# A gated cross-attention block with a quantised MLP: other PSUM banks for keys and activations, statistics over pairs, single tiles in a new order

## What was changed

- Keys no longer pass through bank_T: their projection goes in turn through the four bank_H banks, and all projected keys stay in SBUF. The projection of a group waits for the copy out of the same bank four groups before.
- The quantised activations are transposed in bank_T; the order of bank_T's users is kept by waits on the copy before. Hidden chunks take the four bank_H banks in turn; the last group's chunks 0 and 1 go to bank_A and bank_S, and its output to bank_T.
- One bn_stats reads a pair of tiles interleaved, so that its two halves are the two tiles' statistics; bn_aggr is gone.
- The fold has one VectorE operation less, and each result has a semaphore of its own.
- Normalising and quantising go by single tiles: normalising 11 tiles on POOL and 21 on DVE (28 and 4 before), quantising 18 on POOL and 14 on DVE (30 and 2 before). ReLU takes 26 chunks on ACT and 10 on DVE (27 and 9 before).
- Scores, row maxima, exponentials, transposed probabilities, attention and residuals go by pairs; each hidden chunk, each output chunk and the base of the output are stages of their own. All numbers in DUE are new.
- One of the four fills of the hidden buffers stays on DVE (two before); the others follow later on POOL. TensorE's opening has 25 matmuls on zeros in place of 30, and 41 further ones in five places of the early order (ahead of, between and behind the folds, then around the first attention).

The diff, cut to its core:

```diff
+HBYTES_DVE = 1
 TILES = [2, 4, 4, 4, 4, 4, 4, 4, 2]
-ROOTS = [((1, 0),), ((1, 1),), ((1, 2),), ((1, 3),), ((1, 4),), ((1, 5),), ((2, 0),), ((1, 6),), ((2, 1),), ((2, 2),), ((1, 7),), ((2, 3),), ((2, 4),), ((1, 8),), ((2, 5),), ((2, 6),), ((2, 7),), ((2, 8),)]
-RING = 4
-XN_ON_POOL = [2, 3, 4, 4, 4, 4, 3, 2, 2]
-XQ_ON_POOL = [2, 3, 4, 4, 4, 4, 4, 4, 1]
-RELU_ON_ACT = [3, 4, 3, 3, 2, 3, 3, 3, 3]
-HBYTES_DVE = 2
-LOADS = ['a', 'x0', 'm k0', 'x1', 'k1 v0', 'x2', 'k2 x3', 'w', 'v1 x4 k3', 'x5 v2', 'k4 x6 v3', 'k5 x7 v4',
- 'k6 x8 v5', 'k7 v6', 'k8 v7 v8']
+ROOTS = [((1, 0),), ((1, 1),), ((1, 2),), ((2, 0),), ((2, 1),), ((1, 3),), ((2, 2),), ((1, 4),), ((2, 3),), ((1,
+    5),), ((2, 4),), ((1, 6),), ((2, 5),), ((1, 7),), ((2, 6),), ((1, 8),), ((2, 7),), ((2, 8),)]
+XN = 'PVVVVPVVVVVPVVVVVPPPVPPPVVVVPVVP'
+XQ = 'PPVPPPPVPVVVPVVVVPPPPVPVPVVPPPVP'
+RELU = ['VVVA', 'AAAA', 'AAAA', 'VAAA', 'AVAA', 'AAVA', 'VVAA', 'AAAV', 'AVAA']
+KEYS_IN_H = 9
+MLP_BANKS = 4
+XQ_BANK = 'T'
+LOADS = ['a', 'x0', 'm k0', 'x1', 'k1 v0', 'x2', 'k2 x3', 'w', 'v1 x4 k3', 'x5 v2', 'k4 x6 v3',
+         'k5 x7 v4', 'k6 x8 v5', 'k7 v6', 'k8 v7 v8']
 ACT_LOADS = [0]
-OPENING = 30
-FILLERS = []
+OPENING = 25
+FILLERS = [3, 16, 6, 11, 5]
...
+        def x_pair(p):
+            g = GROUP[p]
+            return fed(f"x{g}", HALF[p] * 2 * D, 2 * D).rearrange("p (t d) -> p d t", t=2)
...
-        def norm(n):
-            return sb(f"st{n}", [P, B, 6]), sb(f"mv{n}", [P, B, 2]), sb(f"nm{n}", [P, B])
-        st1, mv1, nm1 = norm(1)
-        st2, mv2, nm2 = norm(2)
+        st1, st2 = sb("st1", [P, 3 * B]), sb("st2", [P, 3 * B])
+        nm1, nm2 = sb("nm1", [P, B]), sb("nm2", [P, B])
+        def mean_of(st, t):
+            return st[:, 3 * t + 1:3 * t + 2]
...
-        kpT = ring("kpT", [D, TG * K])
-        sc = ring("sc", [P, TG, K])
-        pr = ring("pr", [P, TG, K])
+        PR_RING = 2 * RING
+        sc = ring("sc", [P, 2, K], n=PR_RING)
+        pr = ring("pr", [P, 2, K], n=PR_RING)
...
+        KEY_BANKS = [bank_H[0], bank_Q if MLP_BANKS < C else bank_H[3], bank_H[1], bank_H[2]]
         def bank_of_keys(g):
-            return bank_H[0] if g == 0 else bank_T
-        xqT_ps = bank_H[0][:, 0:N // 2].bitcast(BF16)
+            return KEY_BANKS[g % C] if g < KEYS_IN_H else bank_T
+        def keys_before(bank):
+            return max(g for g in range(KEYS_IN_H) if KEY_BANKS[g % C] is bank) + 1
+        bank_xq = {"T": bank_T, "H0": bank_H[0], "Q": bank_Q}[XQ_BANK]
+        xqT_ps = bank_xq[:, 0:N // 2].bitcast(BF16)
+        def turn(c, g):
+            return C * g + c if g < LAST else C * g + c - 2
+        def hidden_ps(c, g):
+            bank = (bank_A, bank_S)[c] if g == LAST and c < 2 else bank_H[turn(c, g) % MLP_BANKS]
+            return bank[:, 0:TILES[g] * D]
+        def out_ps(g):
+            return (bank_O if g < LAST else bank_T)[:, 0:TILES[g] * D]
...
+            def constants():
+                nc.gpsimd.memset(ones[:, :], 1.0).then_inc(consts, 1)
+                nc.gpsimd.memset(units_h[:, :], BASE_UNIT).then_inc(consts, 1)
+                nc.gpsimd.memset(sixteen_h[:, :], 0.0).then_inc(bases, 1)
+                nc.gpsimd.memset(less_base[:, :], 0.0).then_inc(bases, 1)
+                pool.wait_ge(bases, 2)
+                nc.gpsimd.memset(sixteen_h[:, 0::32], ACT_SCALE / BASE_UNIT).then_inc(bases, 1)
+                nc.gpsimd.memset(less_base[:, 0::32], -BYTE_BASE / BASE_UNIT).then_inc(bases, 1)
+            def fill_bytes():
+                for i in range(HBYTES_DVE, RING):
+                    nc.gpsimd.memset(h16[i][:, :].bitcast(F32), BYTE_PAIR).then_inc(bytes_pool, 1)
...
+            def wait_bank_T():
+                if in_T:
+                    pe.wait_ge(*in_T[-1])
...
             def fold_mm2():
-                pe.wait_ge(fold_cp, 4)
+                pe.wait_ge(wc2_up, 1)
                 nc.tensor.matmul(bank_H[2][:, 0:D], Wc[:, :], Wc2[:, :], start=True, stop=True).then_inc(fold_mm, 1)
+                pe.wait_ge(bc_up, 1)
                 nc.tensor.matmul(bank_H[1][:, 2 * D:2 * D + 1], Wc2[:, :], bc[:, :], start=True, stop=True).then_inc(fold_mm, 1)
...
             def project_keys(g):
                 if g == 0:
-                    pe.wait_ge(fold_cp, 5)
-                else:
-                    pe.wait_ge(xT_out, g)
+                    pe.wait_ge(mk_up, 1)
+                if g >= KEYS_IN_H:
+                    wait_bank_T()
+                    in_T.append((kp_out, g + 1))
+                elif g >= C:
+                    pe.wait_ge(kp_out, g - C + 1)
+                elif bank_of_keys(g) is bank_H[1]:
+                    pe.wait_ge(wk_up, 1)
                 wait_block(pe, f"k{g}")
                 nc.tensor.matmul(bank_of_keys(g)[:, cols(g, K)], Mk[:, :], fed(f"k{g}"),
                                  start=True, stop=True).then_inc(kp_ready, 1)
             def transpose_x(g):
                 if g == 0:
                     pe.wait_ge(ident_up, 1)
-                else:
-                    pe.wait_ge(kp_out, g + 1)
-                for j in range(TILES[g]):
-                    if j < XN_POOL[g]:
-                        pe.wait_ge(xn_pool, XN_POOL.before(g) + j + 1)
-                    else:
-                        pe.wait_ge(xn_dve, XN_DVE.before(g) + j - XN_POOL[g] + 1)
-                    mm = nc.tensor.transpose(bank_T[:, tile(j)], xn[g % RING][:, tile(j)], ident[:, :])
+                wait_bank_T()
+                in_T.append((xT_out, g + 1))
+                for t in range(START[g], START[g + 1]):
+                    wait_tile(pe, XN, t, xn_pool, xn_dve)
+                    mm = nc.tensor.transpose(bank_T[:, tile(t)], xn[:, t * D:(t + 1) * D], ident[:, :])
                 mm.then_inc(xT_ready, 1)
...
             def transpose_xq(g):
                 if g == 0:
                     pe.wait_ge(ident_h_up, 1)
-                    pe.wait_ge(kp_out, 1)
+                if XQ_BANK == "T":
+                    wait_bank_T()
+                    in_T.append((xqT_out, g + 1))
+                elif g == 0:
+                    pe.wait_ge(kp_out, keys_before(bank_xq))
+                elif XQ_BANK == "Q":
+                    pe.wait_ge(xqT_out, g)
                 else:
                     wait_chunk(pe, 0, g - 1)
-                for j in range(TILES[g]):
-                    if j < XQ_POOL[g]:
-                        pe.wait_ge(xq_pool, XQ_POOL.before(g) + j + 1)
+                for t in range(START[g], START[g + 1]):
+                    wait_tile(pe, XQ, t, xq_pool, xq_dve)
+                    mm = nc.tensor.transpose(xqT_ps[:, tile(t)], xq16[g % RING][:, tile(t)].bitcast(BF16), ident_h[:, :])
+                mm.then_inc(xqT_ready, 1)
+            def hidden(c):
+                def stage(g):
+                    if g == 0:
+                        pe.wait_ge(w1_up, 1)
+                    if g == LAST and c < 2:
+                        pe.wait_ge(x2_done, B)
+                    elif turn(c, g) < MLP_BANKS:
+                        pe.wait_ge(kp_out, keys_before(bank_H[turn(c, g)]))
                     else:
-                        pe.wait_ge(xq_dve, XQ_DVE.before(g) + j - XQ_POOL[g] + 1)
-                    mm = nc.tensor.transpose(xqT_ps[:, tile(j)], xq16[g % RING][:, tile(j)].bitcast(BF16), ident_h[:, :])
-                mm.then_inc(xqT_ready, 1)
-            def hidden(g):
-                pe.wait_ge(xqT_out, g + 1)
-                for c in range(C):
-                    if g == 0 and c == 0:
-                        pe.wait_ge(w1_up, 1)
-                        pe.wait_ge(fold_cp, 6)
-                    elif g and c:
-                        wait_chunk(pe, c, g - 1)
-                    nc.tensor.matmul(bank_H[c][:, cols(g)], w1_q[:, c * P:(c + 1) * P], xqT[g % RING][:, cols(g)],
-                                     start=True, stop=True).then_inc(h_ready, 1)
-            def mlp_out(g):
+                        before, of_group = (turn(c, g) - MLP_BANKS) % C, (turn(c, g) - MLP_BANKS) // C
+                        wait_chunk(pe, before, of_group)
+                    pe.wait_ge(xqT_out, g + 1)
+                    nc.tensor.matmul(hidden_ps(c, g), w1_q[:, c * P:(c + 1) * P], xqT[g % RING][:, cols(g)],
+                                     start=True, stop=True).then_inc(h_up[c], 1)
+                return stage
...
+            def out_base(g):
                 if g == 0:
                     pe.wait_ge(consts, 4)
                     pe.wait_ge(base_cp, 1)
+                elif g < LAST:
+                    pe.wait_ge(y_dve, g)
                 else:
-                    pe.wait_ge(y_dve, g)
+                    wait_bank_T()
+                bank = out_ps(g)
                 for j in range(TILES[g]):
-                    nc.tensor.matmul(bank_O[:, tile(j)], units_h[:, :], base_h[:, :], start=(j == 0), stop=False)
-                for c in range(C):
```

(133 more changed lines are left out.)

295 lines of the change are left out of this document (137 added, 158 removed).

## The program it belongs to

```python
# x: 32 x 128 x 128, ctx: 32 x 120 x 128, mask: 1 x 128 x 120, all float32
def proj(x): return (x @ W1.T + b1) @ W2.T + b2          # the same weights for queries and keys
def fixed_quant(x, frac): return clip(round(x * 2**frac), -128, 127) / 2**frac
def attention(q, kv):
    s = proj(q) @ proj(kv).T / sqrt(128) + mask
    return softmax(s) @ kv
def ffn(x):                                              # hidden width 512
    h = fixed_quant(x, 4) @ fixed_quant(w1, 6).T + fixed_quant(b1, 6)
    h = relu(fixed_quant(h, 4))
    return fixed_quant(h, 4) @ fixed_quant(w2, 6).T + fixed_quant(b2, 6)
x = x + tanh(g_xattn) * attention(layernorm(x), ctx)
x = x + tanh(g_ffn) * ffn(layernorm(x))
```

## Baseline

| what | before |
|---|---|
| median of 2 runs | 67.46 us (67.21 to 67.72) |
| profiled execution, its time | 67.75 us |
| profiled execution, its span | 65.4 us |
| busy in the span: TensorE (PE) | 58.2 us (89%) |
| busy: VectorE (DVE) | 55.6 us (85%) |
| busy: ScalarE (ACT) | 49.7 us (76%) |
| busy: GpSimd (POOL) | 46.4 us (71%) |
| mean granted TensorE clock | 0.974 of full |
| normalising one tile on POOL | 28 times, mean 453 ns |
| quantising one tile on POOL, on DVE | 30 times, mean 457 ns; twice, mean 377 ns |
| bn_stats of one tile | 64 times, 13.9 us busy, mean 276 ns |

### Profiler output for the unedited kernel

The page is one execution under the profiler, slowest core; times in us unless marked ns, Lnnn a source line. Parts: engine busy times, 40 slices in busy tenths (PEclk is TensorE's granted clock), DMA queues, the critical chain, the costliest instruction groups (busy, mean ns, idle before and its releaser), DMA issues.

```text
span 65.4 us, 1702 instructions
## 1 busy us (share of the span) xinstructions
PE 58.2 (89%) x476; PEld 44.4 (68%) x481; DVE 55.6 (85%) x307; ACT 49.7 (76%) x137; POOL 46.4 (71%) x95
## 2 busy tenths in 40 slices
PE   4992899898899999999999999999999989999730
PEld 4982638475487887894989498797697667456510
DVE  4899584859999999989999999999999997994720
ACT  0900535995977999999999999999997982979600
POOL 5958689879988969989956955969914989260000
PEclk9999955999999999999999999999999999999999
DMA  0889999999993000002000030040004004124042
GB/s 0 238 224 347 391 418 406 413 429 413 407 413 128 0 0 0 5 0 85 5 0 10 0 132 29 0 160 0 0 0 162 14 0 160 53 108 159 11 160 80
DMA packets 3467, 9.09 MB, mean 139 GB/s; under 512 B 385, under 2 KB 1026, under 8 KB 3458
## 3 DMA queue, kind: packets, MB, share of 16 engines
q1 hardware_dynamic: 3312, 8.85, 36.0%
q10 hardware_dynamic: 146, 0.13, 0.7%
HBM read 6.88 MB, written 2.10 MB: 137 GB/s over the span
## 4 chain that ended last, share of the span: by engine, by line
PE 67%; ACT 13%; DVE 9%; issue 3%; another core or an unknown queue 2%; POOL 2%; ACTq 0%; DVEq 0%
PE bank_O L487 11%; PE bank_S L430 11%; PE bank_A L446 10%; PE bank_T L408 8%; PE bank_H L472 7%; PE bank_T L421 6%; PE bank_A L439 5%; PE bank_O L482 4%; ACT pr L554 4%; ACT h L581 3%; PE bank_H L461 3%; DVE h L595 3%; DVE y_sb L699 2%; DVE xq L593 2%
## 5 line engine op out<-in xcount | busy, mean ns | idle before, releaser
L339 POOL TENSOR_TENSOR rs<-ve,half 128x4 f32<-128x4 f32 (+1 forms) x18 | 17.0, 944 | 9.9 <-DVE nm L606 9.6
L581 ACT ACTIVATE h<-bank_H,fb_q 128x512 int8<-128x512 f32 (+1 forms) x27 | 16.3, 638 | 2.7 <-remote 1.7
L599 DVE BATCH_NORM_STATS2 st<-feed_sb 128x6 f32<-128x128 f32 x64 | 13.9, 276 | 0.7 <-DMA feed_sb<-in_feed 0.6
L357 POOL TENSOR_SCALAR xq<-feed_sb,nm,rs 128x128 int8<-128x128 f32 x30 | 13.2, 457 | 0.6 <-POOL rs L339 0.2
L554 ACT ACTIVATE pr<-sc,mn 128x120 f32<-128x120 f32 x32 | 12.2, 385 | 1.1 <-DVE mn L651 0.8
L347 POOL TENSOR_SCALAR xn<-feed_sb,nm,rs 128x128 f32<-128x128 f32 x28 | 12.3, 453 | 0.3
L430 PEld LDWEIGHTS bank_S<-kpT,xaT 128*128 128x128 f32 x64 | 8.5, 199 | 2.6 <-issue 1.9
L430 PE MATMUL bank_S<-kpT,xaT 128*128 128x120 f32 x64 | 9.2, 287 | 0.2 <-issue 0.2
L446 PE MATMUL bank_A<-feed_sb,prT 120*128 120x128 f32 x64 | 9.1, 281 | 0.2 <-ACT prT L563 0.2
L663 DVE SCALAR_TENSOR_TENSOR feed_sb<-bank_A,rec,feed_sb 128x128 f32<-128x128 f32 x32 | 9.0, 341 | 0.1
L487 PE MATMUL bank_O<-w_q,h 128*128 128x128 bf16 x128 | 9.1, 220 | 0.0
(11 more groups left out here) (73 smaller groups left out, 84.6 us busy)
## 6 DMA issues: line engine op xcount, KB each, us to landing
feed_sb<-in_feed SPq DMA_DIRECT2D x3, 752.0 KB, 10.3
out_y<-y_sb SPq DMA_DIRECT2D x7, 256.0 KB, 2.0
feed_sb<-in_feed SPq DMA_DIRECT2D x2, 496.0 KB, 9.9
feed_sb<-in_feed SPq DMA_DIRECT2D x1, 624.0 KB, 12.6
feed_sb<-in_feed SPq DMA_DIRECT2D x1, 514.0 KB, 7.3
feed_sb<-in_feed SPq DMA_DIRECT2D x2, 256.0 KB, 4.9
feed_sb<-in_feed SPq DMA_DIRECT2D x1, 512.0 KB, 9.1
feed_sb<-in_feed SPq DMA_DIRECT2D x1, 504.0 KB, 14.2
```

What stands on the lines that cost most here:

```text
L339: nc.gpsimd.tensor_tensor(rs[:, cols], ve[:, cols], half[:, 0:cols.stop - cols.start], ALU.pow).then_inc(rs_done, 1)
L357: nc.gpsimd.tensor_scalar(low_byte(xq16[g % RING], tile(j)), x_of(g, j), nm2[:, of(g, j, 1)], rs[:, root_cols(2, g, j)], ALU.add, ALU.mult ...
L581: nc.scalar.activation(low_byte(h16[g % RING], hcols(c, g)), bank_H[c][:, cols(g)], ACT.Relu, bias=fb1_q[:, c:c + 1]).then_inc(h_act[c], 1)
L599: nc.vector.bn_stats(st[:, START[g] + j, :], x_of(g, j)).then_inc(st_done, 1)
```

## Expected

The prediction took TensorE, VectorE and ScalarE, full together, to bound the middle (at most half a microsecond gained), with the gain from both ends; the sum of about 3 us gave 64.6 us, range 62.6 to 67.2 us.

## Timing with the edit

New time over old: 1.076, so slower.

The changed kernel takes 72.72 us (median of 11 runs, 72.01 to 74.59), beside 67.72 us (10 runs, 66.70 to 68.69) for the kernel before. The ratio is 1.076, with a 95% interval of 1.068 to 1.084: it is slower. Its span is 71.4 us where it was 65.4 us.

A forecast was written before the change was run, and what follows sets the result against it.

The forecast's parts named there:

- The bank of the activations: At the end: bank_T for transposed activations, with separate banks for the last group, removes the 0.70 us ReLU wait; about 1 us back.
- At most half a microsecond from the middle: Middle: TensorE, VectorE and ScalarE are full together and none gets much less to do; gain at most half a microsecond.
- The keys ahead: Opening: TensorE keeps all its matmuls; earlier keys, with the fillers, should keep the clock up, worth about 0.7 us.
- The rival named: Middle: VectorE becomes the only limit, 29 added tiles cost 10.3 us, middle grows some 3 us; 68.0 us (within 2%: chance 0.19).
- The opening: Start of the kernel: one fill leaves VectorE's chain, aggregation and fold shrink, and the clock stays up.
- the terms for fill, aggregation, fold and clock: Opening: one fill off the chain 0.91 us, aggregation and shorter fold some 0.3 us, clock about 0.7 us.
- The term of 0.7 us for the clock: Opening: fillers and earlier keys keep TensorE's clock up, from a mean of 0.83 between 5 and 10 us; about 0.7 us.
- The end: Last group: bank_T and separate banks spare transposes of activations the wait for the previous group's ReLU; about 1 us back.
- VectorE's sum: VectorE: saves 6.2 us aggregation, one fill, some 2 us bn_stats; adds about 5.8 and 4.5 us of tiles; about even.

## Afterwards

### Why the prediction was wrong

The prediction said 64.6 us, faster with a chance of 0.70, in a range of 62.6 to 67.2 us. The kernel took 72.72 us beside 67.72 before, a ratio of 1.076 (1.068 to 1.084).

The main cause, as far as the runs show it, is the new banks, above all that quantised activations are transposed in the bank that also takes the transposed x: in the old order of stages the new banks for keys and activations take the kernel from 66.93 to 72.25 us, about as slow as the whole change. Put into the old order of stages one after the other, the parts of the change gave these times (us):

| what the kernel has of the change | median | range |
|---|---|---|
| nothing (the kernel before, measured beside the next two) | 67.60 | 67.48 to 67.98 |
| pairwise statistics, shorter fold, stages by pairs, the last group's banks | 66.93 | 65.70 to 67.23 |
| and activations transposed in x's bank | 70.73 | 69.35 to 71.35 |
| and keys projected ahead in the four hidden banks | 72.25 | 71.52 to 72.83 |
| and the new shares of tiles on VectorE and GpSimd | 71.91 | 71.48 to 74.18 |
| and the new order, ReLU shares, fills and fillers: the whole change | 72.72 | 72.01 to 74.59 |

So the shared bank costs 3.8 us, the keys ahead 1.5 us, and the new order wins none of it back. These prices hold for adding the parts in this sequence, in the old order. The new order without the new banks wasn't measured, so what it costs by itself stays open.

Point by point:

- **The bank of the activations was booked as a gain; this is the step that failed.** The prediction took one wait out of the chain at the end, the ReLU of 0.70 us of the group before, since the activations left bank_H0, and expected about 1 us from that and the last group's banks. It didn't ask what bank_T's other user would do, and put no price on the bank in the middle. In the kernel with activations in x's bank and the old order, TensorE waited for copies out of that bank: weight loads 2.5 us for copies of x and 1.1 us for copies of activations, matmuls 1.8 and 0.7 us, partly in the same time. The wait for the ReLU came to only 1.3 us, in two waits, in the kernel before as in the one with the activations back in bank_H0. It was traded for a wait for ScalarE's copy of x, which stands behind exponentials and ReLUs, and the trade cost 3.8 us.
- **In the whole change the loss shows elsewhere.** No transpose there waits for the other's copy out of x's bank. The order starts the x of a group later: before, TensorE transposed the x of the sixth group ahead of the activations of the second, and now it does so behind those of the fourth. The row maxima of the fourth and of all later groups now stand behind the residual of the one before, and all but one of them behind its second statistics. One lap of attention, residual, statistics, row maxima, exponentials, transposes is 6.8 us long, and the residuals of the third to the eighth group follow each other by 6.54 us in place of 4.97, about 7.8 us over five groups. That the order was bent by the bank is argued, not shown; two attempts with the new banks kept, one with scores and row maxima brought forward and one with all that they need, took 98.3 and 85.4 us. The whole change in its new order with the activations back in bank_H0 wasn't tried.
- **"At most half a microsecond from the middle" took full engines for the only limit.** The middle lost 10.1 us from the first to the ninth residual. The engines became less busy (VectorE 4.59 of 5 us between 35 and 40 us, 4.97 before), so there it was order and buffers, not work, that bound them.
- **The keys ahead were counted as free.** They keep TensorE's work the same, but no hidden chunk may start until all keys have left its bank. In the old order that put five groups of keys in front of one attention, and the step between the second and third residual took 7.9 us, against 4.8 us with the keys put back.
- **The rival named, VectorE as the only limit through 29 more tiles, did not come true.** With the shares alone put in, the kernel took 71.91 us beside 72.25 without. That was in the old order, whose waits left VectorE room. This rival gave 68.0 us, within 2% of the kernel before, so it had neither the cause nor the size.
- **The opening gained in part.** The first residual came 1.25 us earlier, of the 1.9 us that the terms for fill, aggregation, fold and clock come to. The term of 0.7 us for the clock failed. In the profiled execution TensorE stood at 1.2 GHz, half of full speed, for the same 3.4 us as before (a mean of 0.83 over 10 us then, 0.66 over 5 us now; 0.17 x 10 / 0.5 and 0.34 x 5 / 0.5), only later, behind a stretch in which it was busy for 4.09 of 5 us. The fillers didn't remove the drop reliably: of twelve executions of the changed kernel six had a mean granted clock of 0.993 to 1.000 and took 72.01 to 72.72 us, and six had 0.967 to 0.976 and took 73.52 to 74.59. In the changed kernel with GpSimd's three fills issued as twelve quarter fills, in an execution without that drop, the way from the first to the third residual took 8.82 us in place of 10.20, so by estimate some 1.4 us of the 10.1 in the middle is this drop. In the kernel before the runs show nothing to win: seven executions with a mean of 0.989 to 1.000 took 66.33 to 68.11 us, thirteen with 0.970 to 0.974 took 66.69 to 67.72.
- **The end gained more than said**: from the ninth residual to the last result 5.65 us in place of 8.47. It couldn't outweigh the middle.
- **VectorE's sum was off on one side.** bn_stats by pairs saved 1.5 us and aggregation 6.2 us, about as told; VectorE's busy time still rose from 55.6 to 59.3 us. In it are 2.67 us in which a 128x4 operation waited while GpSimd ran its fills. The price of that stall in the kernel's time isn't shown, as the run meant to remove it left it standing.

The Trainium skill, "Perfetto Trace Analysis", section "Matmuls", advises that independent groups of matmuls rotate through different PSUM banks, so that the copy out of one overlaps the matmuls of the next. The runs agree: with x and activations in one bank the kernel took 70.73 us, with a bank for each 66.93 us.

### What to carry to other kernels

When a buffer moves to another bank, look up who else uses the bank and which engine's list empties it, and how far ahead of each other the two users ran: here x and activations, several groups apart, waited for each other's copies in one bank for up to 1.8 us at a time. Before taking work from an engine, see whether it is the one that binds: 5.6 us less on VectorE brought at most some 0.7 us where TensorE was full. In lists of fixed order a stage can be moved only together with everything that it needs, as moves of single stages cost up to 32 us here.

### What the runs showed of the hardware

- A 128x4 tensor_scalar on VectorE, elsewhere 0.17 us long, took 2.67 us while GpSimd ran three fills one behind the other, and 3.05 us with the same fills in twelve pieces. It ended each time with the last piece, within 0.03 us. So it waited for the whole row of fills and not for one. The Trainium skill, "SBUF — State Buffer", section "Who interferes with whom", says that a tensor_scalar in the modes that use two ports contends with GpSimd for a shared pair of ports, an exclusive lock held for a whole instruction. The trace agrees that one of them blocks fully, though the wait here covered three instructions in one run and twelve in the other, 2.67 and 3.05 us, and not one. That the operation ran in such a mode isn't shown.
- One bn_stats over 256 interleaved elements took 423 ns, against 276 ns for 128, and gave the statistics of both tiles without an aggregation.
